# Attention and mixture-of-experts layer on eight cores: expert weights staged in 216 parts, shared down weights loaded in eight parts, eight residual buffers, and projections shifted towards the first value step of a chunk

### What is the reference?

```python
x = x + attention(layernorm(x))          # x: (4, 4096, 1024) f32, 16 heads of 64,
                                         # Q, K, V and output projections are circulant 1024 x 1024
h = layernorm(x)
scores = softmax(h @ gate_w.T)           # 8 experts
topk_w, topk_i = top_k(scores, 2); topk_w = topk_w / topk_w.sum() * 2.5
g = silu(h @ w_gate[e]) * (h @ w_up[e])  # 1024 -> 1408 for each expert
y = sum over the 2 chosen e of topk_w * (g @ w_down[e])
x = x + y + (silu(h @ sw_gate) * (h @ sw_up)) @ sw_down   # shared expert, 1024 -> 2816
```

### Which lines change?

Expert weights are staged in 216 row-tile copies instead of 24 whole-matrix ones, released evenly by the count of finished value steps. The residual buffers x1a go from four to eight, four of them in a second place, and are loaded up to eight jobs ahead. The first routed gather is released one down job earlier. The second shared down weights are loaded in eight parts, each behind a step's gathers, and VectorE's combine of tile n comes one pair of units later. In the distribution of projection slots, the step that holds a chunk's first value product has weight four, the others one.

```diff
 NPR = (NFT + 1) // 2
+NPC = 2 * NDT + NFT
 UA, UR = 0, 2 * NFS
...
     n, f = group_slots(q) // 2, (GRP_WORK + 1) // 2
-    if i < f:
-        return q, range(n * i // f, n * (i + 1) // f)
-    return q, range(n + n * (i - f) // (GRP_WORK - f), n + n * (i + 1 - f) // (GRP_WORK - f))
+    lo, hi = (0, f) if i < f else (f, GRP_WORK)
+    w = [4 if (u - i + k) % SPC == 1 else 1 for k in range(lo, hi)]
+    done = (0 if i < f else n)
+    return q, range(done + n * sum(w[:i - lo]) // sum(w), done + n * sum(w[:i - lo + 1]) // sum(w))
...
                  at("prodS1", [128, NFS, 1024], BF16, SET_AT[1] + 16384)]
-        x1a = at("x1a", [128, 4, 512], F32, S2_AT + 83968)
+        x1aL = at("x1aL", [128, 4, 512], F32, S2_AT + 83968)
+        x1aH = at("x1aH", [128, 4, 512], F32, E_AT + 22528)
+        x1a = [(x1aH if i & 4 else x1aL)[:, i % 4, :] for i in range(8)]
         C_AT = SET_AT[0] + 45056
...
             def load_x1a(d):
-                sp.dma_start(out=x1a[:, d % 4, :],
-                             in_=x1s[d % 8, :, (d // 8) * 512:(d // 8 + 1) * 512]).then_inc(s_x1aL[d % 4], 16)
+                sp.dma_start(out=x1a[d % 8],
+                             in_=x1s[d % 8, :, (d // 8) * 512:(d // 8 + 1) * 512]).then_inc(s_x1aL[d % 8], 16)
...
             load_xs(1)
+            for d in range(4, 8):
+                load_x1a(d)
             for d in range(16):
...
                 sp.dma_start(out=x1s[d % 8, :, (d // 8) * 512:(d // 8 + 1) * 512],
-                             in_=x1a[:, d % 4, :]).then_inc(s_x1aS[d % 4], 16)
-                if d >= 2 and d + 2 < 16:
-                    sp.wait_ge(s_x1aS[(d + 2) % 4], 16 * ((d + 2) // 4))
-                    load_x1a(d + 2)
+                             in_=x1a[d % 8]).then_inc(s_x1aS[d % 8], 16)
+                if d >= 2 and d - 2 < 8:
+                    sp.wait_ge(s_x1aS[(d - 2) % 8], 16)
+                    load_x1a(d + 6)
...
-            def stage(e):
+            def stage(i):
+                e, t = i // NPC, i % NPC
                 rows = slice(128 * e, 128 * (e + 1))
-                gp.dma_start(out=wgb[rows, :].rearrange("p (t f) -> p t f", f=F),
-                             in_=wg[e].rearrange("(t p) f -> p t f", p=128)).then_inc(s_stg, 16)
-                gp.dma_start(out=wub[rows, :].rearrange("p (t f) -> p t f", f=F),
-                             in_=wu[e].rearrange("(t p) f -> p t f", p=128)).then_inc(s_stg, 16)
-                gp.dma_start(out=wdb[rows, :].rearrange("p (t d) -> p t d", d=D),
-                             in_=wd[e].rearrange("(t p) d -> p t d", p=128)).then_inc(s_stg, 16)
+                if t < 2 * NDT:
+                    m, t = t // NDT, t % NDT
+                    gp.dma_start(out=(wgb, wub)[m][rows, t * F:(t + 1) * F],
+                                 in_=(wg, wu)[m][e, 128 * t:128 * (t + 1), :]).then_inc(s_stg, 16)
+                else:
+                    t -= 2 * NDT
+                    gp.dma_start(out=wdb[rows, t * D:(t + 1) * D],
+                                 in_=wd[e, 128 * t:128 * (t + 1), :]).then_inc(s_stg, 16)
...
             load_pair(1)
-            for p in range(2, NPAIR):
-                if p == 2:
+            done = 0
+            for u in range(0, SPP * (NPAIR - 1), 4):
+                p = u // SPP + 2
+                if u:
+                    gp.wait_ge(s_pv, u)
+                else:
                     gp.wait_ge(s_qk0, NQK)
                     gp.wait_ge(s_v0, 8)
-                else:
-                    gp.wait_ge(s_proj, NJOB * (p - 2))
-                load_pair(p)
-                for e in ((0,), (1,), (2,), (3, 4), (5,), (6, 7))[p - 2]:
-                    stage(e)
+                if u % SPP == 0 and p < NPAIR:
+                    if p > 2:
+                        gp.wait_ge(s_proj, NJOB * (p - 2))
+                    load_pair(p)
+                till = NPC * E * (u + 4) // (SPP * (NPAIR - 1))
+                for i in range(done, till):
+                    stage(i)
+                done = till
...
                 gp.dma_start(out=wdS[h][dh][:], in_=swd[dh]).then_inc(s_wdS[dh], 16)
+            def load_wd1(i):
+                dh, f = i // 4, slice((0, 6, 11, 17)[i % 4], (6, 11, 17, 22)[i % 4])
+                gp.dma_start(out=wdS[1][dh][:, f, :], in_=swd[dh, :, f, :]).then_inc(s_wdS[dh], 16)
...
             gp.wait_ge(s_widx, 1)
-            gp.wait_ge(s_stg, 16 * 3 * E)
+            gp.wait_ge(s_stg, 16 * NPC * E)
             for j in range(NBLK):
...
                     gp.wait_ge(s_gu, 2 * UR)
-                    gp.wait_ge(s_dn, 12)
+                    gp.wait_ge(s_dn, 11)
                 elif j == 1:
...
                 elif j == 1:
-                    for i in range(4):
-                        gp.wait_ge(s_x1aS[i], 64)
+                    for i in range(8):
+                        gp.wait_ge(s_x1aS[i], 32)
                 else:
...
                 load_ws(1, q)
-                if q in (4, 7):
-                    load_wdS(1, (q - 4) // 3)
                 for n in range(2 * (q - 2), min(NTO, 2 * (q - 1))):
...
                                           ).then_inc(s_gB[n % 2], 16)
+                if q >= 3:
+                    load_wd1(q - 3)
...
                     pe.wait_ge(s_dnE, 16 * h + d - 1)
-                pe.wait_ge(s_wdS[dh], 16 * (h + 1))
+                pe.wait_ge(s_wdS[dh], 16 + 64 * h)
                 for ft in range(NFS):
...
                 for s in range(2):
+                    if j == 0 and s == 0:
+                        for r in range(4, 8):
+                            act.wait_ge(s_x1aS[r], 32)
                     if j:
...
                 u, w = UR + NPR * j + i, BLK * min(2, NFT - 2 * i)
+                if i == 0 and j == 1:
+                    for r in range(4, 8):
+                        dve.wait_ge(s_x1aS[r], 32)
                 if i == 0 and j >= 2:
...
             for d in range(16):
-                dve.wait_ge(s_x1aL[d % 4], 16 * (d // 4 + 1))
+                dve.wait_ge(s_x1aL[d % 8], 16 * (d // 8 + 1))
                 dve.wait_ge(s_dn, DA + d + 1)
-                dve.tensor_tensor(x1a[:, d % 4, :], x1a[:, d % 4, :], psD[d % 2][:],
-                                  ALU.add).then_inc(s_dnE, 1)
+                dve.tensor_tensor(x1a[d % 8], x1a[d % 8], psD[d % 2][:], ALU.add).then_inc(s_dnE, 1)
...
                 shared_prod(1, i)
-                if i >= 6 and i % 2 == 0 and (i - 6) // 2 < NTO:
-                    combine((i - 6) // 2)
+                if i >= 8 and i % 2 == 0 and (i - 8) // 2 < NTO:
+                    combine((i - 8) // 2)
             for d in range(16):
```

More of the change, by code:

```diff
@@ L270, in build_program @@
         s_dn, s_dnE, s_ydE = sem("dn"), sem("dnE"), sem("ydE")
-        s_x1aL = [sem(f"x1aL{i}") for i in range(4)]
-        s_x1aS = [sem(f"x1aS{i}") for i in range(4)]
+        s_x1aL = [sem(f"x1aL{i}") for i in range(8)]
+        s_x1aS = [sem(f"x1aS{i}") for i in range(8)]
         s_ys = [sem(f"ys{i}") for i in range(2)]
@@ L355, in sync_program @@
             sp.dma_start(out=acc[:], in_=x1s[8:16].rearrange("t p d -> p t d")).then_inc(s_ac, 16)
-            for i in range(4):
-                sp.wait_ge(s_x1aS[i], 64)
+            for i in range(8):
+                sp.wait_ge(s_x1aS[i], 32)
             def load_ob(T):
```

### Where does the old version spend its time?

One profiled execution on the slowest core, in us unless ns is written; L12 is line 12 of the kernel. 1 busy time (PEld: TensorE's weight loads), 2 busy tenths in 40 slices (PEclk: granted clock), 3 DMA queues, 4 the chain that ended last, 5 costly groups with the idle time before them and its releaser, 6 DMA issues.

```text
span 2521.2 us, 51707 instructions; the slowest of 8 cores (2483.6 to 2521.2 us)
## 1 busy us (share of the span) xinstructions
PE 2312.5 (92%) x19749; PEld 1347.6 (53%) x19749; DVE 793.3 (31%) x1183; ACT 1247.7 (49%) x1466; POOL 226.1 (9%) x249
## 2 busy tenths in 40 slices
PE   5899989997899889989998996999999999997699
PEld 3555554544455454543344444777777777753344
DVE  7443433333333423334562110111111111114321
ACT  6799989997889878896611100121211111111110
POOL 1000000100001000030203200100100000102200
PEclk9999999999999988899999998999999999998899
DMA  8694979299996990062249729999999999958841
GB/s 241 110 103 93 150 132 108 35 108 107 111 99 73 108 109 4 2 143 76 83 109 193 151 84 297 324 331 326 327 328 322 329 325 331 317 138 182 198 116 58
DMA packets 90985, 427.25 MB, mean 169 GB/s; under 512 B 7408, under 2 KB 7424, under 8 KB 78592
## 3 DMA queue, kind: packets, MB, share of 16 engines
q0 software_dynamic: 52688, 329.04, 62.9%
q1 hardware_dynamic: 38064, 94.91, 11.3%
HBM read 482.66 MB, written 122.68 MB: 240 GB/s over the span
## 4 chain that ended last, share of the span: by engine, by line
PE 80%; DMA 8%; issue 5%; DVE 4%; ACT 2%; DVEq 0%; SPq 0%; POOL 0%; ACTq 0%; POOLq 0%
PE psO L643 17%; PE psD L787 9%; PE psGU L770 9%; PE psGU L763 9%; PE psS L625 8%; PE psP L599 6%; PE psD L739 6%; PE psP L605 4%; PE psGU L724 4%; PE psGU L717 4%; DMA gA<-ysd,sloti 3%; PE psX L659 2%; DMA x1a<-x1s 2%; DMA wS<-sgu 1%; ACT PT L885 1%
## 5 line engine op out<-in xcount | busy, mean ns | idle before, releaser
L885 ACT ACTIVATE PT<-psS 128x1024 bf16<-128x1024 f32 x1024 | 993.8, 1029 | 172.3 <-PE psS L625 163.2
L643 PE MATMUL psO<-PT,Vp 64*128 64x512 bf16 x4096 | 668.5, 389 | 48.2 <-DVE osb L988 30.4
L897 ACT ACTIVATE gs_sb<-psGU 128x512 bf16<-128x512 f32 x226 | 130.0, 575 | 763.6 <-PE psGU L763 427.0
L625 PE MATMUL psS<-QTp,KTp 64*128 64x512 bf16 x2048 | 420.0, 389 | 25.6 <-issue 13.2
L643 PEld LDWEIGHTS psO<-PT,Vp 64*128 64x128 bf16 x4096 | 230.3, 95 | 247.1 <-issue 195.6
L1049 DVE TENSOR_TENSOR prodR<-psGU,gs_sb 128x512 bf16<-128x512 f32 x138 | 89.2, 647 | 553.9 <-PE psGU L770 553.9
L770 PE MATMUL psGU<-xsT,wuR 128*128 128x256 bf16 x2024 | 246.2, 274 | 14.5 <-DVE prodR L1049 14.5
L763 PE MATMUL psGU<-xsT,wgR 128*128 128x256 bf16 x2024 | 245.2, 274 | 6.6 <-DMA wuR<-wub,widx 6.6
L787 PE MATMUL psD<-wdR,prodR 128*128 128x512 bf16 x1012 | 222.1, 379 | 3.0 <-DVE prodR L1049 1.0
L996 DVE RECIPROCAL invl<-osb 64x128 f32<-64x128 f32 x256 | 221.4, 912 | 3.1
L770 PEld LDWEIGHTS psGU<-xsT,wuR 128*128 128x128 bf16 x2024 | 199.3, 99 | 39.0 <-issue 14.8
(11 more groups left out here) (146 smaller groups left out, 1371.1 us busy)
## 6 DMA issues: line engine op xcount, KB each, us to landing
wgb<-wg POOLq DMA_DIRECT2D x8, 2816.0 KB, 43.0
wub<-wu POOLq DMA_DIRECT2D x8, 2816.0 KB, 72.4
wdb<-wd POOLq DMA_DIRECT2D x8, 2816.0 KB, 97.8
wS<-sgu POOLq DMA_DIRECT2D x22, 1024.0 KB
xst<-xf SPq DMA_DIRECT2D x32, 512.0 KB, 6.9
xsd<-zt SPq DMA_DIRECT2D x1, 11776.0 KB, 126.7
xsN<-xsd SPq DMA_DIRECT2D x23, 512.0 KB
ysd<-yb SPq DMA_DIRECT2D x46, 256.0 KB, 15.3
```

What stands on the lines that cost most here:

```text
L625: mm = pe.matmul(psS[g % 2][:, h * 512:(h + 1) * 512], KTp[b][rows, kt * 128:(kt + 1) * 128], QTp[b][rows, c * 512:(c + 1) * 512], start=T ...
L643: mm = pe.matmul(psO[:, o:o + 512], Vp[b][rows, kt, 64 * head:64 * head + 128], PT[rows, g % NPT, o:o + 512], start=(kt == 0 and not secon ...
L885: act.activation(PT[:, g % NPT, :], psS[g % 2][:], AF.Exp, bias=-12.0, scale=0.125).then_inc(s_exp, 1)
```

### How fast was the old version?

| what | value |
|---|---|
| device time, median of 3 runs (lowest to highest) | 2499.14 us (2496.97 to 2503.53) |
| the profiled execution's own time | 2522.79 us |
| its span, slowest core (core 1) | 2521.2 us |
| spans of the eight cores | 2483.6 us (core 4) to 2521.2 us |
| PE / ACT / DVE busy, whole span | 2312.5 / 1247.7 / 793.3 us |
| PE busy of 850 us from 300 to 1150 us; ACT busy there; granted clock | 773.07 us; 732.26 us; 0.94 |
| L724 (shared up product), idle time before it, on DVE prodS L1039 | 37.8 us on core 1, 31.5 us on core 4 |
| wdS<-swd, us from issue to landing, one of 4 | 27.9 us |

### Faster or slower?

Faster: a run takes 2.9% less time than it did.

| | before | changed |
|---|---|---|
| device time | 2496.97 to 2503.53 us | 2427.13 and 2428.92 us |
| ratio of these, 95% interval | | 0.9713 [0.9681, 0.9745] |
| the profiled execution's own time / its span | 2522.79 / 2521.2 us | 2428.92 / 2427.3 us |
| PE busy of the span | 2312.5 us (92%) | 2272.5 us (94%) |
| first shared down job starts, median of the 8 cores | 1436.0 us | 1374.8 us |

The last two lines of the table are worked out from each core's first and last matmul with prodS, in one profiled execution of each kernel. They say where the time came from: 61 us before the first down job, 13 us behind it.

A forecast was written before the change was run, and what follows sets the result against it. The prediction took TensorE to bound nearly the whole kernel. Gains of 10 us in attention, 10 us at the first routed block and 25 us in the last stage summed to 45 us, giving 2454 us, between 2434 and 2478 us.

The forecast's parts named there:

- The staging: Expert-weight copies in attention: small, even parts move no fewer bytes, may shorten some issue waits; counted as nothing.
- Four shares in the first value step: Attention: four projection shares give TensorE work during its 28.4 us wait for VectorE's copy of psO; 10 us.
- First routed block: Residual loads issued before the first gather, which starts one down job earlier; some 19 us on this core, counted 10 us.
- the second term: Last shared stage: eight parts behind the gathers and a later combine take 25 us off TensorE's 37.8 us loss.
- the way to a slower kernel: Down-weight parts delay wS loads, 5 us in nine steps; staging slows instruction fetch, some 15 us; 2510 us, slower 0.04.

### Why the forecast of 45 us was right in direction and too small

The measured gain is 71 us (0.9713 of the time before; 65 us, 0.974, when both kernels were timed once more), where 45 us were forecast, and the time, 2427 to 2429 us, lies below the forecast range of 2434 to 2478 us. The forecast added three gains: 10 us in attention, 10 us at the first routed block, 25 us in the last shared stage.

**The staging: the step that failed.** The forecast said that the staging in small, even parts "moves no fewer bytes" and that it counts nothing for it. That is the main cause of the outcome: with only the staging put back to whole matrices in bursts, the changed kernel takes 2467 to 2469 us and starts its first shared down job at 1414.6 us instead of 1374.8 us, 40 us later. The bytes are the same (427.3 MB over the DMA queues in both); what differs is how long the DMA engines are full without a break. While they are, TensorE has gaps, most of them of 1 to 5 us, in which the profile shows nothing that it waits for. These issue waits were 31.3 to 42.8 us per core before and are 5.2 to 9.4 us now; with the bursts put back they are 30.7 to 41.1 us. The forecast had read one row of them, 13.2 us, and priced it at nothing; its one reason, the equal bytes, does not bear on them. What is left of them bears the same mark: on all eight cores of the changed kernel, every issue gap of 1 us or more lies between 290 and 358 us. A copy of 11776 KB that fills a buffer with zeros (xsd) ends there, beside the staging, and the DMA share is again 1.00 (slowest core, 311 to 341 us).

The trace ties these gaps to the arrival of instructions. The larger of its two instruction queues carries 171 packets and 2.80 MB, 16 KB each, one about every 11 us in attention. In the kernel before, TensorE had 108 issue gaps of 1 us or more on its eight cores from 150 to 1240 us, and every one ended 0.6 to 1.6 us after such a packet had arrived; by chance about one in eleven would. The packet started within 2.5 us of the gap's start and took 1.3 us (median), where all packets of the changed kernel took 1.0 us: what is late is mainly its start, not its transfer. In all 108 cases the DMA engines were at least 0.86 busy in the gap and the 5 us before it. This is a coincidence in time, without an exception; no kernel varied the fetching of instructions alone, and why the packet starts late under full engines stays open. The Trainium skill (Runtime: NRT & Kernel Launch, Instruction fetch mechanics) says that each sequencer fetches its instructions in 16 KiB blocks over a DMA queue of its own, and that the cost is mostly hidden. The block size agrees with the 16 KB here; "mostly hidden" does not hold under the bursts, where up to 5.9 us at a time and some 36 us in all were not.

A gap costs more than its length, because the clock falls too. In the trace's record of the kernel before, the granted clock fell to 0.50 of full speed (the 1.2 GHz level; 1.00 is the 2.4 GHz level) 72 times on the eight cores from 150 to 1240 us, 57 of them beginning in or within 6 us of an issue gap of 1 us or more. From 150 to 1240 us that is 39 us a core at this level, against 8 us in the changed kernel. One minus the granted clock, summed from 150 us to the first down job, estimates the loss: 26.5 us before, 8.5 us in the changed kernel, 19.6 us with the bursts put back (medians of the cores). So the bursts cost 29 us of issue waits and an estimated 11 us of clock, together the 40 us measured. In the kernel with whole matrices released evenly, the core with 25.6 us more issue waits lost an estimated 15 us more to the clock and reached the first down job 47.8 us later; 7 us of that stay open.

Two cores of the kernel before had a fall of another kind. Their granted clock stood at 0.81, between the two levels, from about 932 to 1079 us, most of that time with the DMA engines idle and TensorE busy (48.78 of 50 us). ScalarE did 43 steps there in 50 us, and 50 steps in the same 50 us on a neighbouring core at 1.00. By the same estimate this cost each of the two some 28 us. These two are the slowest cores of the profiled execution, with mean clocks of 0.965 and 0.969; in the later timed executions of the kernel before, on two chips, every core had 0.976 or more, so this fall is no part of the 65 us measured there. Why only these two cores fell is open.

**Four shares in the first value step: right in mechanism and nearly in size.** The forecast was that more projection work in the step with a chunk's first value product would cover TensorE's wait for VectorE's copy of psO (the attention output), for 10 us. With the old distribution put back the changed kernel takes 2435 us, 6 to 8 us more, and that wait goes from 15.3 to 27.5 us in the median core. Some 12 us of wait gave 8 us of time. That 10 us came near it is in part luck: the forecast's own terms, two slots of 0.4 us in 28 chunks, multiply to 22 us, and it gave no reason for taking less than half. With the staging still in bursts the shares may be worth more; that was not measured.

**First routed block: the wait for the residual loads went as told, and the size fits as far as the traces show it.** The forecast was that with eight residual buffers VectorE, and so TensorE, no longer waits for loads queued behind the weight gathers, and that the first gather starts one down job earlier, for 10 us. The wait behind the residual loads (10 to 15 us on the five cores that had it) is gone on all. The wait for the first gather of weights, which was to go too, was 3 to 7 us and is still 4 to 5 us on seven of the eight cores; waits for the gathered tokens and for the store behind a block's output take part of the place. All of TensorE's waits in the 300 us from the first down job were 14 to 24 us before, 21 us in the middle; they are 8 to 14 us now, 13 us in the middle, and 7 to 12 us, 9 us in the middle, when the changed kernel is run once more. That is 8 to 12 us less, read from the traces; no run isolates it.

**Last shared stage: the second term mis-sized, 8 us instead of 25.** The forecast was that loading the second shared down weights in eight parts, each behind the gathers of expert outputs, and combining one pair of units later would take away 25 of some 35 us that TensorE waited for VectorE. These stalls (30 to 38 us) did vanish. But GpSimd issues in one fixed order: each of the eight parts now goes out just ahead of the next load of wS (shared gate and up weights), and GpSimd must wait for a combine before it can issue the second pair of gathers ahead of that part. The loads of wS also land later. On the four cores whose landings the trace tells, the last eight of them took 11 to 22 us on each core, median 15 us; with the old whole loads put back, two of the eight took 20 to 29 us and the other six 8 to 13 us. TensorE consumes one in 13.8 us, so it waits 23 to 30 us for wS instead. With the old loads and the old combine put back, the time rises by only 8 us and the old wait returns. The forecast named this delay of wS as part of the way to a slower kernel, at 5 us in each of nine steps, and then gave it no term of its own in the sum.

The four parts together, 40 + 8 + 8 + 8 = 64 us, are close to the 65 us of the second timing and leave 7 us open against the 71 us of the first. The closeness is better than its parts. Before the first down job 61 us were gained in the profiled executions, and the two parts that act there, each put back alone, show 40 + 8 = 48 us. The other 13 us are not shown by any run: no kernel put back both parts at once, and the clock estimate above was 7 us higher in the kernel before than in the one with only the bursts put back.

### What carries over to other kernels?

Bulk copies that nobody needs soon still have a price while they fill the DMA engines: look at the stretches with a DMA share of 1.0 and compare the steps done there with those of a quiet stretch. Release such copies in small parts, paced by the progress of the bounding engine; here small parts in a burst gave back none of the 40 us, and whole matrices at an even pace about 10 us in the median core and next to nothing in the slowest. And when a wait is taken out of an in-order queue, ask what now stands ahead of the next load that has no slack.

### What was not expected of the hardware?

With the DMA engines full (share 1.00 to 1.03), TensorE had issue gaps of up to 6.2 us; those of 1 us or more ended shortly after a packet of the instruction queue arrived. In the kernel before they and the shorter ones came to 31 to 43 us per core. In the changed kernel, at equal bytes and a share of 0.5 to 0.8 in most of attention, there were 5 to 9 us, nearly all of them in the one stretch that was still full. With whole matrices released evenly, one launch had cores with 14.7 and with 40.5 us of such gaps, and spans 50 us apart. On two cores of the kernel before, the granted clock stayed at 0.81 of full speed for about 150 us, although TensorE was busy for 97% of it where the DMA engines were idle; in the changed kernel the lowest mean over any 100 us from 150 to 1180 us was 0.95.
